# Transposes of the probabilities moved ahead of sums and counting in a graph-attention loop

### Which function is being tuned?

```python
xw = jnp.einsum('nf,rfg->rng', h, W)
out_j = xw[edge_type, src]
out_i = xw[edge_type, dst]
logits = jax.nn.leaky_relu((out_i @ q + out_j @ k)[:, 0], NEG_SLOPE)
alpha = _segment_softmax(logits, dst, n)
agg = jax.ops.segment_sum(alpha[:, None] * out_j, dst, num_segments=n)
...
h = jax.nn.relu(h)          # two such layers (L0_gnn_ref)
x = _layernorm(x + _L0_gnn_ref(x, ...), axis=-1)
x = _layernorm(x + _L1_gnn_ref(x, ...), axis=-1)   # three convolutions
```

### Which lines change?

In PE's stream the transposes of group g-1 stand directly behind the logits of g, ahead of the sums and the counting of g-2. In the epilogue of a layer the transposes of the last group stand ahead of the sums of the one before. Nothing else is changed, and no other engine's stream.

```diff
                         logits(g, k, i, b[k])
+                        if not first or k >= 1:
+                            turn_probs(g - 1, (k - 1) % TURN)
                         if not first or k >= 2:
                             sums(g - 2, (k - 2) % TURN)
                             turn_of = i if k >= 2 else i - 1
                             if not whole or turn_of >= COUNT_FROM[l]:
                                 count_edges(turn_of, (k - 2) % TURN)
-                        if not first or k >= 1:
-                            turn_probs(g - 1, (k - 1) % TURN)
                         if whole and l == 0:
                             prepare_counts(g)
...
+                turn_probs(NG - 1, TURN - 1)
                 sums(NG - 2, TURN - 2)
-                turn_probs(NG - 1, TURN - 1)
                 count_edges(TURNS - 1, TURN - 2)
```

### Where does the old version spend its time?

One profiled execution on the slowest core, in us unless ns is written; L12 is line 12 of the kernel. 1 busy time (PEld: TensorE's weight loads), 2 busy tenths in 40 slices (PEclk: granted clock), 3 DMA queues, 4 the chain that ended last, 5 costly groups with the idle time before them and its releaser, 6 DMA issues.

```text
span 2877.3 us, 69814 instructions
## 1 busy us (share of the span) xinstructions
PE 2140.7 (74%) x13109; PEld 1664.8 (58%) x13110; DVE 1854.4 (64%) x8259; ACT 1232.1 (43%) x3697; POOL 1668.9 (58%) x1823
## 2 busy tenths in 40 slices
PE   6567677777676777777777777777777747999995
PEld 3356566656565656546666666666656634565553
DVE  5577777777777777657777777877777781020104
ACT  3345555555555555435555555555555530010000
POOL 3567777777777777637777777777777720001000
PEclk9789999999999999889999999999999978999997
DMA  6623444444444444544444444444444428747670
GB/s 222 187 73 102 118 117 115 115 116 117 119 118 118 115 120 118 166 167 114 116 119 118 116 116 112 120 115 120 116 119 116 121 63 340 287 203 288 262 297 22
DMA packets 269565, 411.57 MB, mean 143 GB/s; under 512 B 51740, under 2 KB 225622, under 8 KB 266440
## 3 DMA queue, kind: packets, MB, share of 16 engines
q1 hardware_dynamic: 209506, 291.70, 28.2%
q0 software_dynamic: 55440, 116.19, 17.2%
q10 hardware_dynamic: 4566, 3.04, 0.4%
HBM read 252.58 MB, written 158.16 MB: 143 GB/s over the span
## 4 chain that ended last, share of the span: by engine, by line
PE 28%; DVE 25%; issue 23%; DVEq 12%; ACT 8%; ACTq 1%; DMA 1%; POOL 0%; SPq 0%; POOLq 0%
PE bank L1433 14%; DVEq L857 5%; DVE oh_key L956 4%; DVE hT L936 4%; ACT shrink L1169 3%; DVE neg_max L948 3%; ACT hT L1175 3%; PE bank L1354 3%; PE bank L1339 3%; DVE running L966 3%; PE bank L1309 2%; DVE here L936 2%; PE bank L1347 2%; DVE oh_low L954 2%; DVE neg_old L939 2%
## 5 line engine op out<-in xcount | busy, mean ns | idle before, releaser
L541 POOL DMA_INDIRECT msg<-table,stage x1664 | 1579.1, 949 | 621.0 <-issue 484.2
L1167 ACT ACTIVATE hT<-hT,neg_max 128x256 f32<-128x256 f32 x832 | 422.4, 508 | 845.1 <-DVE neg_max L948 829.8
L1347 PE MATMUL bank<-ident,hT 128*128 128x128 f32 x1664 | 378.2, 311 | 397.7 <-ACT hT L1167 394.0
L1354 PE MATMUL bank<-msg,hT 128*128 128x130 f32 x3328 | 597.3, 305 | 1.5 <-ACT hT L1180 1.5
L1339 PE MATMUL bank<-ident,msg 128*128 128x128 f32 x3328 | 557.1, 294 | 8.6 <-DMA msg<-table,stage 8.5
L1347 PEld LDWEIGHTS bank<-ident,hT 128*128 128x128 f32 x1664 | 184.2, 150 | 560.7 <-ACT hT L1167 552.8
L924 DVE SCALAR_TENSOR_TENSOR acc<-acc,shrink,bank 128x130 f32 x832 | 286.5, 344 | 342.6 <-PE bank L1354 255.8
L966 DVE SCALAR_TENSOR_TENSOR running<-running,keep,bank 128x200 f32<-128x200 f32 x1188 | 495.7, 417 | 10.1 <-PE bank L1364 0.7
L1339 PEld LDWEIGHTS bank<-ident,msg 128*128 128x128 f32 x3328 | 475.1, 206 | 26.9 <-DMA msg<-table,stage 12.0
L1354 PEld LDWEIGHTS bank<-msg,hT 128*128 128x128 f32 x3328 | 474.5, 205 | 2.5 <-ACT hT L1180 2.5
L936 DVE CUSTOM_DVE_ANT_0 hT<-bank,hT 128x256 f32<-128x256 f32 x832 | 349.0, 419 | 120.6 <-ACT hT L1175 113.2
(11 more groups left out here) (251 smaller groups left out, 1621.3 us busy)
## 6 DMA issues: line engine op xcount, KB each, us to landing
counts<-running SPq DMA_DIRECT2D x1188, 100.0 KB
count_in<-counts SPq DMA_DIRECT2D x24, 4900.0 KB, 14.2
msg<-table,stage POOLq DMA_INDIRECT x1664
table<-rows_out SPq DMA_DIRECT2D x50, 520.0 KB, 2.7
erows<-edge_rows SPq DMA_DIRECT2D x208, 54.0 KB
edge_rows<-H SPq DMA_DIRECT2D x12, 512.0 KB, 5.2
out_dram<-hN SPq DMA_DIRECT2D x1, 1536.0 KB
Wsb<-in_L_gnn_W_dram ACTq DMA_DIRECT2D x2, 512.0 KB, 12.9
```

Of the source, the lines that this page charges most:

```text
L541: pool.indirect_dma_start(msg[:, k, t, 0:width], None, source, bass.IndirectOffsetOnAxis(ap=stage[:, column:column + 1], axis=0),).then_in ...
L1167: act.activation(prob[:, k % 2, :], logit[:, k % 2, :], ACT.Exp, bias=neg_max[:, m:m + 1]).then_inc(s.pd, 1)
L1347: ins = pe.transpose(bank[2 + k % 2][:, t * P:(t + 1) * P], prob[:, k % 2, t * P:(t + 1) * P], ident[:, :])
L1354: ins = pe.matmul(bank[4 + k % 2][:, 0:ROW], probT[:, k % 2, t * P:(t + 1) * P], msg[:, k, t, :], start=(t == 0), stop=(t == 1))
```

### What were the times without the change?

| | |
|---|---|
| time, median of 3 | 2881.82 us |
| profiled execution | 2879.12 us, span 2877.3 us |
| granted clock of TensorE, whole span | 0.931 |
| PE busy | 2140.7 us (74%) |
| DVE busy | 1854.4 us (64%) |
| POOL busy | 1668.9 us (58%) |
| ACT busy | 1232.1 us (43%) |

### What was predicted before the run?

The prediction took a new loop through TensorE, VectorE and ScalarE as the bound: 3.44 us a group against 2.18, so 728 x 1.26 = 917 us on top of the kernel before, roughly 3780 us, range 3600 to 3920.

### Faster or slower?

New time over old: 1.3014, so slower.

The changed kernel takes 3749.28 us (median of 4 runs, 3738.15 to 3752.88) against 2882.8 us (4 runs) for the kernel before: a ratio of 1.3014, 95% interval 1.2992 to 1.3037, or 867 us more. The profiled execution spans 3746.4 us; the granted clock over the span fell from 0.931 to 0.87.

A forecast was written before the change was run, and what follows sets the result against it.

The forecast's parts named there:

- the rival that the accumulation had slack to spare: VectorE's accumulation has more slack than read, so late sums cost nothing; about 2870 us; chance 0.02 within 0.5%, 0.02 faster.
- The transposes can't start earlier.: TensorE ahead of the transposes: 397.7 us idle awaiting the exponentials, so taking them first can't start them earlier.
- The period of a group: New loop through TensorE, VectorE and ScalarE: 3.44 us a group against 2.18 before, about 1.26 us more.
- Seven groups of eight pay: VectorE's 2.79 us idle at each turn's head hides the later sums; the other groups pay, 728 x 1.26 = 917 us.
- The clock: Granted clock, 0.93 over the run, may fall somewhat as TensorE idles more, adding a little; no size given.
- The first turns without counting pay a little less.: First turns of layer 0, which have no counting: a slightly smaller loss per group; no size given.

### Why was the prediction right?

The forecast was 3780 us, 3600 to 3920, with a chance of 0.96 for slower; the kernel took 3749.28 us.

- **Main cause.** Moving PE's transposes ahead of the sums closed a loop: exponentials on ScalarE, transposes and sums on TensorE, accumulation and maximum on VectorE, next exponentials. VectorE takes its stream in order, and the accumulation stands ahead of the maximum. Its idle time ahead of the accumulation rose from 342.6 to 1286.3 us, so the rival that the accumulation had slack to spare did not hold. With only the sums behind the transposes and the counting left ahead, the kernel took 3735.45 us; with only the counting behind them, 3195.68. With VectorE's accumulation and running counts put behind its new maximum, TensorE's new order took 3050.2 us and its old order 3037.07: the same move costs 13 us there, and 867 here.
- **"The transposes can't start earlier."** Right. They started 0.56 us after the start of the exponentials in the changed kernel (2001.80 to 2002.36) and 0.57 in the kernel before (1403.45 to 1404.02), and TensorE's idle time ahead of them rose from 397.7 to 1250.7 us. An operation that is waiting for its operand gained nothing here from a place further ahead, and what was put behind it inherited its wait. The Trainium skill, PSUM — Partial Sum Buffer, section Engine vs sequencer instructions, says that matmuls start and complete in program order. The trace agrees: the sums started at 2002.63, behind the transposes at 2002.36, though ScalarE had moved their operand to SBUF by 1999.66.
- **The period of a group.** I summed 3.44 us: 0.84 from the exponentials to the product behind the transposes, 0.69 for the sums, 0.16 to the accumulation, and 1.75 from there to the next exponentials. Three groups at full clock took 3.25 on average, 0.19 less. Their terms: 0.83 (2001.80 to 2002.63), sums 0.61 in place of 0.69, 0.16 to the accumulation (2003.24 to 2003.40), and to the next exponentials 1.46, 1.95 and 1.54, or 1.65 on average in place of 1.75. The oversized terms were the sums, read where they follow the logits directly, and the way from the accumulation on. Over seven groups of the turn at 1.00 the period is 3.29 (2046.32 to 2069.38), and over all turns 3.43, as many of them ran at a lower clock. That the sum meets this last figure is luck: two terms too long made up for a clock that was not in it.
- **Seven groups of eight pay.** I said that at the head of a turn the later sums hide behind an idle time that VectorE has anyway. The traces bear this out: it is idle there for 2.80 us in the changed kernel and 2.79 before, and the step from the last exponentials of a turn to the first of the next is 5.14 us on average against 5.17. The seven other steps average 3.43 us against 2.24 over all turns. That is 1.19 us a group where I had 1.26, and over 728 groups 866 us, where I had 917 and the loss was 867. What was too large is mostly the difference to the period before: I took 2.18 us from five groups of one turn, and the mean is 2.24, which makes 44 of the 51 us.
- **The clock.** I said that it may fall and add a little. It fell from 0.931 to 0.87 over the span. Turns at 0.77 to 0.79 took 29.6 to 30.2 us against 28.20 at 1.00, a mean of 29.18 in five: about 1 us a turn, so I estimate 100 us for 104 turns. How much of that the kernel before paid too is not shown. My sum had no term for it, and it fits because its period was too long by about as much (3.44 where full clock gave 3.29).
- **"The first turns without counting pay a little less."** Right. In layer 0 five turns have no counting, and their seven steps average 3.37 us against 2.70 before: 0.67 us a group in place of 1.19, or some 18 us less in all.

What I had not separated is the counting. Behind the wait alone it costs 314 us (3195.68), by a second loop through the running count; behind late sums the difference is only 14 (3749.28 against 3735.45). The likely reason, argued and not tested, is that the running count stands behind the accumulation anyway, and so its product is there in time: VectorE is idle for 9.0 us ahead of the running counts with both late. The two prices can't be added.

### What carries over to other kernels?

Before moving an operation ahead on an in-order engine, look at what ends its idle time: if that is its own operand, the move has nothing to gain, and all that it overtakes gets its wait. Then follow what was overtaken to its consumer and see what stands behind that in the consumer's stream; if the next input of the moved operation does, the move closes a loop, and the new period is the sum around it, where that is longer than the old period. The price belongs to the pair of orders. Before judging the producer's order, move the consumer's waiting operation behind what makes the next input, and measure what that costs by itself: here the producer's move cost 13 us in place of 867, and the consumer's new order 155.

### What did the runs show of the hardware?

The granted clock alternated between neighbouring turns that do the same work: 0.79, 1.00, 0.77, 0.97, 0.79. TensorE was busy for 13.73 us of the 28.20 in the turn at 1.00 and for 18.56 of 30.16 in the one at 0.77. The four matmuls of the sums took 0.61 us where the granted clock was 1.00 (2005.40 to 2010.50) and 1.07 where it was 0.50 (2012.67 to 2013.74). The clock fell in between, in the stretch 2010.84 to 2011.84, which was granted 0.63; PE had been busy for 2.70 of the 5.10 us from 2005.40 on and idle for 0.60 us ahead of 2010.54:

```profile
2010.54 0.28 PE L1335 MATMUL bank<-erows,mask_w 128*128 128x256 bf16 x1 [0.60 <-issue]
...
2012.19 0.68 PE L1347 MATMUL bank<-ident,hT 128*128 128x128 f32 x2 [0.36 <-ACT hT L1167]
2012.67 1.07 PE L1354 MATMUL bank<-msg,hT 128*128 128x130 f32 x4
```

The Trainium skill, TensorE: Matmul & The Clock Gate, Part 1, says that the activity gate of this clock sets two levels only, 1.2 and 2.4 GHz. The trace agrees: it has stretches at 0.50 and at 1.00, and a turn at 0.79 is a mixture of them. PE was busy for 61% of the span in the changed kernel and for 74% before, and yet two of these five turns ran at or near the upper level. What set the level in a turn is not shown.
